# An encoder and decoder by two nested Strassen steps instead of one, with sums made in place and by accumulating DMA

## What was changed

One Strassen step over the whole product is now split again: each of the four passes (encoder halves 0 and 1, decoder halves 0 and 1) has seven outer products, and each of them seven inner products of 512 x 512 by 512 x 512. An outer operand is built in SBUF, block by block of 128 x 2048: a plain load of the first term, a negation in place by ScalarE where the recipe needs one, and then GpSimd issues loads with `accum_op=ALU.add` onto the same block. Outer sums that are used again are copied out to HBM. The inner sums S and T are made by VectorE, in place, in the slots of the loaded blocks. GpSimd makes no sums any more; it only issues transfers. A PSUM tile is now two banks, an inner product takes two such tiles, and the other two belong to the next product. Evacuation adds onto parts held in SBUF; the second outer product of a pass is added by VectorE to the first one's part and written to the other buffer. The last combinations are accumulating transfers: SBUF onto SBUF, HBM onto SBUF, and for the second decoder half SBUF onto the output in HBM.

```diff
-KP = 2
-NT = 8
...
+KT = 4
+COLS = KT * N
+HALF = COLS // 2
+NT = 4
+PAIRS = NT // 2
+
+A_SLOTS, W_SLOTS, RING = 5, 6, 3
+
+
+
+
+PASSES = [("enc", 0), ("enc", 1), ("dec", 0), ("dec", 1)]
+
+O1, O2, O6, O5, O4, O3, O7 = range(7)
+OUTER = [("A11", "B11"), ("A12", "B21"), ("S2", "T2"), ("S1", "T1"), ("A22", "T4"), ("S4", "B22"), ("S3", "T3")]
+
+RECIPES = {
+    "A11": ("A11", False, []), "A12": ("A12", False, []), "A22": ("A22", False, []),
+    "S1": ("A21", False, ["A22"]), "S2": ("A11", True, ["A21", "A22"]),
+    "S3": ("A21", True, ["A11"]), "S4": ("S2", True, ["A12"]),
+    "B11": ("B11", False, []), "B21": ("B21", False, []), "B22": ("B22", False, []),
+    "T1": ("B11", True, ["B12"]), "T2": ("B12", True, ["B11", "B22"]),
+    "T3": ("B12", True, ["B22"]), "T4": ("T2", True, ["B21"]),
+}
+
+POSITIONS = 7
+FRESH_BANK = [True, True, False, False, False, True, False]
+A_OF = ["11", "11", "11", "22", "21", "12", "11"]
+W_OF = ["11", "E", "E", "E", "12", "21", "22"]
+
+SUB_OF = ["11", "22", "21", "21", "22", "11", "12"]
+FIRST_PART = [True, True, True, False, False, False, True]
+LAST_PART = {"21": 3, "22": 4, "11": 5, "12": 6}
+SUBS = ["21", "22", "11", "12"]
+A_BLOCKS = ["11", "21", "22", "12"]
+W_BLOCKS = ["11", "12", "22", "21"]
...
+def target(u):
+
+    m = main_buffer(u)
+    o = u % len(OUTER)
+    to = 1 - m if o in (O2, O5) else m
+    onto = 1 - m if o == O3 else m
+    return to, onto
+
+
+def output_of(u):
+
+    m = main_buffer(u)
+    return {O2: [(1 - m, "11")], O3: [(m, "12")], O7: [(1 - m, "22"), (m, "21")]}.get(u % len(OUTER), [])
...
+def is_kept(u, side):
+    (kind, half), o = what(u)
+    name = OUTER[o][side]
+    if kind == "enc" and half == 0 and name in ("S1", "S2", "S3", "S4"):
+        return True
+    return name == "T2" or name == "S2" and kind == "dec"
...
+        a_raw = sb("a_raw", [P, A_SLOTS, COLS])
+        w_raw = sb("w_raw", [P, W_SLOTS, COLS])
+        a_hi = sb("a_hi", [P, RING, HALF], f32r)
+        a_lo = sb("a_lo", [P, RING, HALF], f32r)
+        w_hi = sb("w_hi", [P, RING, HALF], f32r)
+        w_lo = sb("w_lo", [P, RING, HALF], f32r)
+        quarter = [sb(f"quarter{b}", [P, 4, NT * N]) for b in range(2)]
...
+        ps = [ctx.enter_context(nc.psum_tensor(f"ps{i}", [P, 2 * N], f32)) for i in range(2 * PAIRS)]
...
+            def load(u, side, b):
+                if u >= OUTERS:
+                    return
+                name, (term, _, _) = recipe(u, side)
+                s = SLOT[side][u][b]
+                wait_source(sp, u, side, term, b)
+                if KEPT_BEFORE[side, u, b]:
+                    sp.wait_ge(kept[side][s], KEPT_BEFORE[side, u, b])
+                sp.dma_start(raw[side][:, s, :], source(u, side, term, b)).then_inc(loaded[side][s], 16)
+
...
+                if pos == 3 and v < OUTERS:
+                    sp.wait_ge(w_summed, SUMS_EACH * u + T1)
+                    load(v, 1, "12")
+                    sp.wait_ge(a_split, chunks(u, 3))
+                    load(v, 0, "21")
+                    sp.wait_ge(w_split, chunks(u, 3))
+                    load(v, 1, "22")
+                if pos == 4 and v < OUTERS:
+                    sp.wait_ge(a_split, chunks(u, 4))
+                    load(v, 0, "22")
+                if pos == 5 and v < OUTERS:
+                    sp.wait_ge(w_split, chunks(u, 5))
+                    load(v, 1, "21")
+                    sp.wait_ge(a_summed, SUMS_EACH * u + S4)
+                    load(v, 0, "12")
...
+            def add_term(u, side, b, i):
...
+                if i > 0:
+                    pool.wait_ge(term_added[side][s], TERMS_BEFORE[side, u, b] + 16 * i)
+                elif negate:
+                    pool.wait_ge(negated, NEG_COUNT[u, side, b])
...
+                pool.dma_start(raw[side][:, s, :], source(u, side, terms[i], b), accum_op=ALU.add).then_inc(term_added[side][s], 16)
...
+            def add_buffers(u, s):
+
+                m = main_buffer(u)
+                q = u * POSITIONS + LAST_PART[s]
+                wait_evac(pool, q, PAIRS - 1)
+                pool.dma_start(part(1 - m, s), part(m, s), accum_op=ALU.add).then_inc(added[1 - m][s], 16)
+
+            def add_spilled(u, s):
+                m = main_buffer(u)
+                i, j = AT[s]
+                pool.wait_ge(added[1 - m][s], ADDED[u, 1 - m, s])
+                wait_stored(pool, m, s, STORED[of_outer(u, O4), m, s])
+                pool.dma_start(part(m, s), spilled[u // len(OUTER), i, j, :, :], accum_op=ALU.add).then_inc(added[m][s], 16)
+
+            def add_result(u, b, c, s):
+
+                wait_complete(pool, u, b, s)
+                w = u - len(OUTER)
+                for at, block_of in output_of(w):
+                    if block_of == c:
+                        wait_stored(pool, at, s, STORED[w, at, s])
+                pool.dma_start(result(u, c, s), part(b, s), accum_op=ALU.add).then_inc(final_stored[b][s], 16)
...
+                if pos == 2:
+                    for i in range(2):
+                        add_term(v, 0, "11", i)
+                        add_term(v, 1, "11", i)
+                    keep(v, 0, "11")
+                    keep(v, 1, "11")
+                if pos == 4:
+                    add_term(v, 1, "12", 0)
+                if pos == 5:
+                    add_term(v, 0, "21", 0)
+                    add_term(v, 1, "22", 0)
+                    add_term(v, 1, "12", 1)
+                    add_term(v, 0, "21", 1)
+                    add_term(v, 1, "22", 1)
+                if pos == 6:
+                    add_term(v, 0, "22", 0)
+                    add_term(v, 0, "22", 1)
+                    keep(v, 1, "12")
+                    keep(v, 0, "21")
+                    keep(v, 1, "22")
+                    keep(v, 0, "22")
+                if pos == 0 and u < OUTERS and u > 0:
+                    add_term(u, 1, "21", 0)
+                    add_term(u, 1, "21", 1)
+                    keep(u, 1, "21")
+                if pos == 1 and u < OUTERS and u > 0:
+                    add_term(u, 0, "12", 0)
+                    add_term(u, 0, "12", 1)
+                    keep(u, 0, "12")
...
+            def negate(u, side, b):
+                act.wait_ge(loaded[side][SLOT[side][u][b]], FIRST[side, u, b])
+                act.activation(slot(side, u, b), slot(side, u, b), ACT.Copy, scale=-1.0).then_inc(negated, 1)
...
+            for step in range(STEPS):
+                if step < PRODUCTS:
+                    make_hi(step, 0)
+                    make_hi(step, 1)
+                if step == 1:
+                    act.wait_ge(biases_loaded, 32)
+                if 0 < step <= PRODUCTS and BY_ACT[step - 1]:
+                    evacuate(step - 1)
+                for u, b, c, s in FINISH_AT.get(step, []):
+                    if what(u)[0] != ("dec", 1):
+                        finish(u, b, c, s)
+                for at, _, u, side, b in NEG_ORDER:
+                    if at == step:
+                        negate(u, side, b)
...
+            def sum_w(u, pos):
+                b11, b12, b22, b21 = (slot(1, u, b) for b in W_BLOCKS)
+                e = slot(1, u, "E")
+                if pos == 1:
+                    wait_loaded(dve, 1, u, "12")
+                    wait_loaded(dve, 1, u, "22")
+                    if u > 0:
+                        dve.wait_ge(w_split, chunks(u - 1, 4))
+                    dve.tensor_tensor(e, b22, b12, ALU.subtract).then_inc(w_summed, 1)
+                if pos == 2:
+                    dve.wait_ge(w_split, chunks(u, 1))
+                    dve.tensor_tensor(e, e, b11, ALU.add).then_inc(w_summed, 1)
+                if pos == 3:
+                    wait_loaded(dve, 1, u, "21")
+                    dve.wait_ge(w_split, chunks(u, 2))
+                    dve.tensor_tensor(e, b21, e, ALU.subtract).then_inc(w_summed, 1)
+                    wait_kept(dve, 1, u, "12")
+                    dve.wait_ge(w_summed, SUMS_EACH * u + T3)
+                    dve.tensor_tensor(b12, b12, b11, ALU.subtract).then_inc(w_summed, 1)
...
+            def evacuate(q):
+                u, pos = divmod(q, POSITIONS)
+                to, onto = target(u)
+                s = SUB_OF[pos]
+                if FIRST_PART[pos]:
+                    wait_writable(u, s)
+                    before = onto
+                else:
+                    before = to
+                    wait_evac(dve, u * POSITIONS + SUB_OF.index(s), PAIRS - 1)
+                for n in range(PAIRS):
+                    cols = slice(2 * n * N, 2 * (n + 1) * N)
+                    dve.wait_ge(tiles_done, tile_done(2 * q + 1, 2 * n + 1))
+                    dve.tensor_tensor(part(to, s)[:, cols], ps[q % 2 * PAIRS + n][:, :], part(before, s)[:, cols], ALU.add).then_inc(dve_evacs, 1)
...
+            for step in range(PRODUCTS + 1):
+                if step < PRODUCTS:
+                    u, pos = divmod(step + 1, POSITIONS)
+                    make_lo_a(step, 0)
```

(256 more changed lines are left out.)

437 lines of the change are left out of this document (137 added, 300 removed).

## What the kernel has to compute

```python
B, L, D, F = (1024, 2, 1024, 4096)
f = jax.nn.relu(jnp.einsum('bld,ldf->bf', x, W_enc) + b_enc)
x_hat = jnp.einsum('bf,lfd->bld', f, W_dec) + b_dec
```

## The kernel as it stood

| what | value |
|---|---|
| time, median of 3 runs | 2478.68 us (2475.9 to 2478.78) |
| the profiled execution's own time | 2478.52 us |
| its span | 2476.5 us |
| TensorE busy | 2444.3 us (99%) |
| VectorE busy | 1025.8 us (41%) |
| ScalarE busy | 844.4 us (34%) |
| GpSimd busy | 932.6 us (38%) |
| DMA | 727.32 MB, mean 294 GB/s |
| mean granted TensorE clock | 0.997 of full |

### One profiled run, no edit

How to read it: one execution, slowest core, us unless ns; L and a number is a source line. 1 busy time by engine, 2 the same in 40 slices (tenths; PEclk the granted TensorE clock), 3 DMA queues, 4 the chain that set the end, 5 groups by cost and what they waited for, 6 DMA issues and landing times.

```text
span 2476.5 us, 25128 instructions
## 1 busy us (share of the span) xinstructions
PE 2444.3 (99%) x10752; PEld 2022.1 (82%) x10752; DVE 1025.8 (41%) x592; ACT 844.4 (34%) x785; POOL 932.6 (38%) x844
## 2 busy tenths in 40 slices
PE   8979999999999999999999999999999999999999
PEld 6868878888888888888888888888888888888887
DVE  4424455435454534445334333453345343333343
ACT  3323334333332333233243333433333333332332
POOL 5956557576587666667200000460005500000000
PEclk9989999999999999999999999999999999999999
DMA  9999999999999999999755445894558945444552
GB/s 397 380 394 377 356 403 386 396 390 409 413 385 394 408 404 388 396 400 400 286 179 187 138 164 200 317 394 163 180 175 343 362 137 178 153 137 143 187 173 74
DMA packets 158079, 727.32 MB, mean 294 GB/s; under 512 B 17808, under 2 KB 17808, under 8 KB 126352
## 3 DMA queue, kind: packets, MB, share of 16 engines
q1 hardware_dynamic: 68976, 402.68, 43.8%
q0 software_dynamic: 88704, 323.00, 33.7%
q10 hardware_dynamic: 288, 0.02, 0.0%
HBM read 557.87 MB, written 167.77 MB: 293 GB/s over the span
## 4 chain that ended last, share of the span: by engine, by line
PE 87%; DMA 7%; POOL 5%; issue 1%; DVE 0%; ACT 0%; POOLq 0%; SPq 0%
PE ps L432 29%; PE ps L434 29%; PE ps L433 29%; DMA we_sum<-terms 3%; DMA x_sum<-terms 3%; POOL terms L298 1%; POOL terms L280 1%; POOL terms L296 1%; POOL terms L294 1%; DMA terms<-xT 1%; POOL terms L292 1%; POOL terms L290 0%; DMA w_raw<-we_sum 0%; POOL we_sum L304 0%; DVE w_lo L388 0%
## 5 line engine op out<-in xcount | busy, mean ns | idle before, releaser
L432 PE MATMUL ps<-a_hi,w_hi 128*128 128x512 f32 x3584 | 1397.3, 390 | 28.2 <-DVE w_lo L388 28.2
L433 PE MATMUL ps<-a_lo,w_hi 128*128 128x512 f32 x3584 | 1396.5, 390 | 0.0
L434 PE MATMUL ps<-a_hi,w_lo 128*128 128x512 f32 x3584 | 1396.4, 390 | 0.0
L386 DVE TENSOR_TENSOR a_lo<-a_raw,a_hi 128x1024 fp32r<-128x1024 f32 x224 | 346.3, 1546 | 1269.0 <-ACT a_hi L328 1269.0
L432 PEld LDWEIGHTS ps<-a_hi,w_hi 128*128 128x128 f32 x3584 | 674.2, 188 | 169.4 <-issue 29.4
L434 PEld LDWEIGHTS ps<-a_hi,w_lo 128*128 128x128 f32 x3584 | 674.1, 188 | 140.4
L433 PEld LDWEIGHTS ps<-a_lo,w_hi 128*128 128x128 f32 x3584 | 674.3, 188 | 140.1
L328 ACT ACTIVATE a_hi<-a_raw 128x1024 fp32r<-128x1024 f32 x224 | 237.3, 1059 | 1471.0 <-PE ps L434 1460.6
L388 DVE TENSOR_TENSOR w_lo<-w_raw,w_hi 128x2048 fp32r<-128x2048 f32 x224 | 593.5, 2650 | 150.2 <-ACT w_hi L330 150.2
L330 ACT ACTIVATE w_hi<-w_raw 128x2048 fp32r<-128x2048 f32 x224 | 426.3, 1903 | 48.9 <-DMA w_raw<-we_sum 42.0
L298 POOL TENSOR_TENSOR terms<-terms 128x1024 f32<-128x1024 f32 x112 | 289.3, 2583 | 16.0 <-DMA terms<-f_raw 12.9
(11 more groups left out here) (20 smaller groups left out, 302.8 us busy)
## 6 DMA issues: line engine op xcount, KB each, us to landing
w_raw<-we_sum SPq DMA_DIRECT2D x64, 1024.0 KB, 8.0
w_raw<-wd_sum SPq DMA_DIRECT2D x64, 1024.0 KB, 6.9
w_raw<-w_enc SPq DMA_DIRECT2D x48, 1024.0 KB, 7.7
terms<-w_enc POOLq DMA_DIRECT2D x96, 512.0 KB, 9.5
terms<-w_dec POOLq DMA_DIRECT2D x96, 512.0 KB, 9.7
w_raw<-w_dec SPq DMA_DIRECT2D x48, 1024.0 KB, 8.2
terms<-f_raw POOLq DMA_DIRECT2D x96, 512.0 KB, 8.9
we_sum<-terms POOLq DMA_DIRECT2D x64, 512.0 KB, 9.2
```

The costliest lines, as they stand in the source:

```text
L386: dve.tensor_tensor(a_lo[:, s, :], a_raw[:, r, :], a_hi[:, s, :].bitcast(f32), ALU.subtract).then_inc(a_split, 1)
L432: pe.matmul(ps[n][:, :], w_hi[:, s, w], a_hi[:, s, x], start=start, stop=False, skip_group_check=True)
L433: pe.matmul(ps[n][:, :], w_hi[:, s, w], a_lo[:, s, x], start=False, stop=False, skip_group_check=True)
L434: last = pe.matmul(ps[n][:, :], w_lo[:, s, w], a_hi[:, s, x], start=False, stop=stop, skip_group_check=True)
```

## Expected

The kernel before was taken as TensorE-bound; 2139 us of matmuls + 50 (VectorE) + 100 (outer sums) + 50 (pass boundaries) + 20 (start) + 50 (end) = 2409, rounded to 2400 us, range 2250 to 2650.

## Measured

The changed kernel takes 2501.45 us (median of 4 runs, 2501.38 to 2505.45); the kernel before took 2478.09 us in the same comparison (4 runs). The ratio is 1.01 with a 95% interval of 1.0082 to 1.0117: about 23 us slower, where 2400 us and a gain were forecast.

What follows compares the result with a forecast made beforehand.

Steps and rivals of the forecast that it cites:

- Matmul work, 9,408 x 227.3 ns = 2139 us: TensorE over the whole kernel: 9,408 matmuls in place of 10,752, at the old time each, 306 us less.
- An accumulating MiB costs two plain ones: DMA queues: weighted so, 738 MB in 2139 us, 345 GB/s, which fits on average; before, up to 413 GB/s.
- accumulating transfers might run at only 100 GB/s, for 2850 us: Strongest way to slower: 197 MB take 1970 us, the other 344 MB 860 us, queues set the time; slower had 0.28.
- 100 us for the preparation of the outer sums: Preparing S2 and T2, about 50 MB weighted, needs 125 us in some 100; 100 us lost over the four passes.
- 50 us for VectorE's uneven load: VectorE needs 9.5 of TensorE's 10.9 us per product; uneven sums may cost 2 us an outer product, 50 us.
- 50 us at pass boundaries: Between passes: buffers not yet stored cost 50 us.
- 20 us for the start, 50 for the end: Kernel's start 20 us; its end 50 us, where three accumulating transfers follow one another.

## Afterwards

### Why the prediction was wrong

The forecast was 2400 us in 2250 to 2650, with a gain at 0.70. The time, 2501 us, is in the range, and the direction is wrong: the change saves 306 us of matmul work, but leaves 361 us of the span outside that work, where 270 were forecast and the kernel before had 32. So 329 us were given back for 306 saved.

The main cause of the measured outcome: building the operand sums of the outer products by accumulating DMA makes TensorE wait. With these transfers turned into plain loads of the same size, number and order, and nothing else changed, the kernel took 2329 us in place of 2501, faster than before. With them and the negations left out altogether it took 2265. An 8 KiB packet had a median of 628 ns in the software queue, which carries the accumulating transfers, and of 309 ns in the same queue once the added terms were plain loads. In the preparation of S2 and T2 in the first decoder pass the DMA engines were full (share 1.01) at 292 GB/s, against 364 GB/s at 0.91 with plain loads. An accumulating term that landed in 7.9 us when the engines had been idle took 20.0 and 21.8 us when they were full. By the Trainium skill ("Collectives: The Full Stack", The bandwidth ceiling: the fold count and why AG ≠ RS ≠ AR) the reducing step of a collective runs at about half the rate of its copying step because the add needs two source reads. The trace agrees in size: 628 to 309 ns is a ratio of 2.03. That a second read is the reason here, no run shows.

Point by point:

- *Matmul work, 9,408 x 227.3 ns = 2139 us.* Right. Whole outer products run at it.
- *An accumulating MiB costs two plain ones.* Right by the packet times above. That accumulating transfers might run at only 100 GB/s, for 2850 us, didn't occur: 8 KiB in 628 ns on each of 16 engines is 209 GB/s (an estimate from the packets' median).
- *100 us for the preparation of the outer sums.* This is the step that failed, in size: it cost 238 us. The third and fourth outer products lose 207 us (164 and 43), and the stalls in the seventh, another 31, nearly went too (to 1) when the terms were loaded plainly; with terms and negations left out the kernel was 237 us faster. The forecast laid 125 us of queue time against a window of some 100 us that it took to be all usable. It isn't: the first terms wait for ScalarE's negation, which stands in its order at the third inner product of the outer product before, and in the first decoder pass the DMA engines had a share of 0.05 for the first 23 of the 76 us ahead of the third outer product. With the negations left out the kernel took 2416 us, 86 us less. The forecast also left out the result stores of the second outer product (4 MiB), which share the queues then, and the backlog, which reached on into the fourth outer product.
- *50 us for VectorE's uneven load.* Wrong, it is nothing visible. Its operations had the estimated durations and it was 71% busy; the outer products without late transfers run at the floor, sums and all. That these 50 us didn't occur hid a part of the miss in the outer sums, which is 138 us there and 92 in the whole time. It was luck that the two errors went opposite ways.
- *50 us at pass boundaries.* Right in size: 46 us at the start of passes two to four. The forecast named buffers not yet stored, and a store has to wait for the addition before it (at 1177 us an addition of buffers took 20.6 us, and a store behind it in the chain 11.9). Most of the loss comes from these additions: with the transfers that combine results made plain, 10 us are left.
- *20 us for the start, 50 for the end.* 14 and 65 us. The end is a chain of three accumulating transfers of 19 to 23 us each (2437.3, 2456.7, 2477.0 us, end at 2499.6); with plain ones the end took 32 us.
- *A cost that had no term.* After a stall TensorE is granted the half clock (1.2 GHz) for a while: matmuls then come every 0.43 us and not every 0.23, the mean granted clock is 0.941 against 0.997 before, and TensorE's busy time is 2202 us for 2139 us of work. So 63 of the 296 us of losses in the table are this aftermath. The Trainium skill ("TensorE: Matmul & The Clock Gate", What's actually happening) says that the throttled state is the default and activity releases it; the trace agrees: behind the stall of 20.6 us in the first decoder pass the granted clock was 0.50 for the first 3 us of matmuls and 1.00 after them.

The causes overlap, so the savings of the runs are not to be added up. What stays open is how much of the 172 us is full engines and how much is the longer single link in a chain of waits, since both shrank when the addition was taken out. The landing times (7.9 us with the engines idle, 20.0 and 21.8 with them full) point to full engines for the one stall that was read. No run starts the loads and negations earlier and leaves the rest as it is.

### What to carry to other kernels

Count an accumulating transfer as two (here 628 ns a packet against 309), and count it in the stretch where it has to be done: here the mean over the span (75% of the DMA engines' time) looked free, while one outer product in seven needed more than its share. Look for what lets the first of these transfers start; a window that begins with a wait in another engine's order is shorter than it seems. And when TensorE is the limit, price a stall with the matmuls at the half clock behind it: here a fifth of the loss.

### What the runs showed of the hardware that was not expected

After the stall of 20.6 us at 1358 us the matmuls came every 0.43 us, and the same occurred after shorter gaps, such as one of 9.2 us that ended at 567.6 us (0.43 us each for some 5 us, then 0.23). The critical chain of the changed kernel from 400 to 700 us shows it, and the windows view gives the granted clock (PEclk) of the two stretches, 0.50 and 1.00:

```profile
567.58 0.76 PE ps L684
568.35 0.43 PE ps L685
568.77 0.43 PE ps L686
...
573.04 0.27 PE ps L684
573.31 0.24 PE ps L685
```

```profile
567.60:573.00 5.40, 5.40 (x13) 4.23 (x14) 5.27 (x4) 3.88 (x5) 0.00 (x0) 0.50 0.76 156
573.00:600.00 27.00, 27.00 (x121) 22.32 (x120) 16.63 (x15) 12.27 (x13) 1.41 (x2) 1.00 0.71 234
```

VectorE's subtraction of 128 x 1024 took 1546 ns on average in the kernel before, beside GpSimd's sums, and 1220 in the changed one, where GpSimd computes nothing. That is 21% less for the same work. Within the kernel before it was 1841 ns from 400 to 600 us, beside GpSimd's sums, and 1226 from 1740 to 1855 us, where GpSimd was idle.
